# Four placement changes in a fused four-layer kernel: where shared-expert tiles, returned rows, a weight scaling and a row square stand

### What is the reference?

```
# L1_ffn: RANK = 8 factors (256 x 256); w_mix holds their sum, scaled by 8 ** -0.5
# L3_ffn, with xt the 2048 rows:
_, ids = jax.lax.top_k(bias_gate, TOPK)              # TOPK = 2 of 7
probs = softmax(gate where chosen, -inf elsewhere)
u = einsum('nh,ehi->eni', xt, Wup) + bup
g = silu(einsum('eni,eij->enj', u, Wgate) + bgate) * u
eo = einsum('enj,ejh->enh', g, Wdown) + bdown
out = einsum('ne,enh->nh', probs, eo)
out = out + (silu(su @ Wsg + bsg) * su) @ Wsd + bsd  # shared expert, su = xt @ Wsu + bsu
```

### What does the change do?

It does four things. All 16 shared tiles of the last mixture come ahead of the 38 slots (NS3 is 16). The first two groups of returned rows are weighed in after the loop over the items and not inside its last two steps. GpSimd scales w_mix two steps later, in the pair loop, after scaled_mean(14, NT). ScalarE's row_square(4) comes after norm3(0), as in the later steps of that loop.

```diff
-NS3 = 12
+NS3 = 16
@@ GpSimd
             scaled_mean(0, 12)
-            pool.wait_ge(sem("mix.sum"), NT)
-            pool.tensor_scalar(w_mix[:, :, :], w_mix[:, :, :], 8.0 ** -0.5, 1.0, ALU.mult, ALU.mult
-                               ).then_inc(sem("mix.sum"), 1)
             add_ffn0(NT - 1, 1)
...
                 elif k == 1:
                     dev2(14, False, False)
                     scaled_mean(14, NT)
+                    pool.wait_ge(sem("mix.sum"), NT)
+                    pool.tensor_scalar(w_mix[:, :, :], w_mix[:, :, :], 8.0 ** -0.5, 1.0, ALU.mult, ALU.mult
+                                       ).then_inc(sem("mix.sum"), 1)
@@ ScalarE
             for k in range(1, NT // 2 + 2):
-                if k == 2:
-                    row_square(4)
                 if k >= 2:
                     norm3(2 * k - 4)
-                if k < NT // 2 and k != 2:
+                if k < NT // 2:
                     row_square(2 * k)
                 if k >= 2:
                     rows_mix(2 * k - 4)
@@ VectorE
                 if 3 <= i < NT + N3:
                     hidden(i)
-                if i == NT + N3 - 1:
-                    returned(0)
-                if i == NT + N3:
-                    returned(1)
...
-            for g in range(2, NG):
+            for g in range(NG):
                 returned(g)
```

### Where does the old version spend its time?

How to read it: one execution, slowest core, us unless ns; L and a number is a source line. 1 busy time by engine, 2 the same in 40 slices (tenths; PEclk the granted TensorE clock), 3 DMA queues, 4 the chain that set the end, 5 groups by cost and what they waited for, 6 DMA issues and landing times. The chain is left out here.

```text
span 851.8 us, 15775 instructions
## 1 busy us (share of the span) xinstructions
PE 738.5 (87%) x4485; PEld 483.0 (57%) x4493; DVE 575.5 (68%) x1319; ACT 430.1 (51%) x952; POOL 354.8 (42%) x606
## 2 busy tenths in 40 slices
PE   4999887888785889889999978999998789999991
PEld 2555443444443557767788556566667356666661
DVE  6899897787765968772222475788877764444457
ACT  3666565777674444332577465666674132333320
POOL 4000652455647741277377463121213751333330
PEclk9999997999997889679999978999998999999996
DMA  7463209999608892536355362000005222222208
GB/s 268 152 220 104 68 7 297 288 261 294 167 1 318 302 292 61 198 106 193 99 163 151 100 194 66 21 20 20 14 2 174 99 94 66 86 87 85 75 22 296
DMA packets 90173, 117.80 MB, mean 138 GB/s; under 512 B 12213, under 2 KB 80472, under 8 KB 88810
## 3 DMA queue, kind: packets, MB, share of 16 engines
q1 hardware_dynamic: 82602, 99.80, 39.9%
q0 software_dynamic: 6768, 16.86, 5.6%
q10 hardware_dynamic: 720, 0.14, 0.1%
HBM read 56.09 MB, written 58.43 MB: 134 GB/s over the span
## 5 line engine op out<-in xcount | busy, mean ns | idle before, releaser
L936 ACT ACTIVATE probs_t<-ps 128x1024 f32<-128x1024 f32 x64 | 65.5, 1024 | 71.2 <-PE ps L1954 71.2
L1217 ACT ACTIVATE ctx_cols<-ctx_cols 128x256 f32<-128x256 f32 x54 | 22.5, 417 | 119.3 <-DVE ctx_cols L1801 119.3
L1365 DVE TENSOR_REDUCE row_max<-ps 128x8 f32<-128x1024 f32 x64 | 77.4, 1209 | 4.5 <-PE ps L1937 4.3
L1801 DVE TENSOR_TENSOR ctx_cols<-ps,ctx_rows 128x512 f32<-128x512 f32 x54 | 37.3, 691 | 63.3 <-PE ps L2435 63.0
L1371 DVE TENSOR_TENSOR work<-ps,row_max 128x1024 f32<-128x1024 f32 x64 | 76.9, 1202 | 1.2
L1954 PE MATMUL ps<-ident,work 128*128 128x128 f32 x512 | 69.2, 278 | 3.3 <-ACT work L930 1.4
L2435 PE MATMUL ps<-early,xt 128*128 x152 | 71.5, 593 | 0.0
L665 POOL DMA_INDIRECT y_rows<-ctx_cols,w2d x38 | 37.6, 990 | 80.4 <-DMA y_rows<-ctx_cols,w2d 47.1
L1954 PEld LDWEIGHTS ps<-ident,work 128*128 128x128 f32 x512 | 56.1, 141 | 16.6 <-ACT work L930 10.6
L2457 PEld LDWEIGHTS ps<-early,ctx_cols 128*128 128x128 f32 x216 | 41.2, 192 | 33.9 <-issue 24.0
L2457 PE MATMUL ps<-early,ctx_cols 128*128 (+1 forms) x216 | 56.3, 384 | 4.4 <-ACT ctx_cols L1222 4.4
(11 more groups left out here) (348 smaller groups left out, 1880.1 us busy)
## 6 DMA issues: line engine op xcount, KB each, us to landing
x_rows<-pad_row SPq DMA_DIRECT2D x1, 17415.0 KB, 72.9
work<-x_rows SPq DMA_DIRECT2D x77, 129.0 KB, 2.1
x_rows<-pad_row SPq DMA_DIRECT2D x1, 7740.0 KB, 36.5
x_rows<-pad_row SPq DMA_DIRECT2D x1, 7611.0 KB, 100.3
early<-in_w3st SPq DMA_DIRECT2D x8, 512.0 KB, 6.3
work<-y_rows SPq DMA_DIRECT2D x16, 256.0 KB, 3.0
early<-y_rows SPq DMA_DIRECT2D x8, 512.0 KB, 7.4
late<-in_w2u SPq DMA_DIRECT2D x1, 2304.0 KB, 8.9
```

The lines of the kernel that those rows point to most:

```text
L936: act.activation(probs_t[:, :, :], ps[:, 4:6, :], ACT.Copy).then_inc(sem("att.evac"), 1)
L1365: dve.tensor_reduce(row_max[:, u, 8 * c:8 * c + 8], scores(c), AX.X, ALU.max).then_inc(sem("att.max"), 1)
L1801: dve.tensor_tensor(s3[:, i % 2], bank(i % 2), b_up[:, e], ALU.add).then_inc(sem("m3.sum"), 1)
```

### What were the times without the change?

| | before |
|---|---|
| median of 3 runs | 848.23 us |
| lowest, highest | 844.75, 853.56 us |
| the profiled execution: time, span | 853.56, 851.8 us |
| mean granted TensorE clock | 0.932 |
| TensorE busy | 738.5 us (87%) |
| VectorE busy | 575.5 us (68%) |
| ScalarE busy | 430.1 us (51%) |
| GpSimd busy | 354.8 us (42%) |

### Faster or slower?

The edit cost 0.95% of the run time.

The kernel after takes 855.07 us (849.82 to 860.45, 12 runs) against 847.51 us (842.72 to 853.56, 12 runs): the ratio is 1.0095, 95% interval 1.0070 to 1.0119, so by the ratio 8.0 us more, between 5.9 and 10.1 (the medians alone differ by 7.6). The profiled executions hide this, as their spans are 851.7 us after and 851.8 us before: two executions of one kernel differ by as much, and the profiled one of the kernel before was the slowest of its 12 (853.56 us).

A forecast was written before the change was run, and what follows sets the result against it. The prediction took the last slot's result to set the end, not TensorE's last item: 5.9 - 2.0 - 0.6 = +3.3 us, plus 0.8 for the mix stage, +4.1 on 848.2; forecast 852.0 us, between 846.5 and 856.5.

The forecast's parts named there:

- The last slot's result: End of the last mixture: its scatter must precede the y_rows loads, so slots running 5.9 us later delay the end.
- The pause ahead of the first slot: Last mixture: TensorE's 3.19 us stand and the slow up behind it cost 5.3 us, filled by 11.2 us of shared steps.
- The shorter path behind the last item: End of the last mixture: up to down takes 5.3 us with no item behind, against 7.3 us, returning 2.0 us.
- Unbroken weighing: End of the last mixture: VectorE has no shared adds between the returned groups, which gives back 0.6 us.
- The mix stage: Pair loop: w_mix scaling (0.62 us) delays norm3(0), row_square(4) delays later steps about 1 us; net +0.8 us, at most 1.6.
- The other side: Last mixture: TensorE keeps full clock, slots start nearly on time, and the mix stage is smoother: 844 us.

### Why was the prediction right in its direction and half in size?

The main cause of the measured outcome, 8.0 us slower (5.9 to 10.1), is the order of the last mixture: all 16 shared tiles ahead of the 38 routed slots, of whose extra 11.2 us of work only 3.9 us fell into idle time. With this part of the change alone (and the returned rows behind the loop, which in the traces gave back 0.8 us or nothing) the kernel took 853.04 us against 846.96, by the ratio 5.4 us more (3.0 to 8.0), and its trace showed 5.8 us more from a fixed instruction before the change's reach to the end. The prediction forecast slower, by 4.1 us of which 3.3 in this stage. Its range of 846.5 to 856.5 held the 855.07 us near its upper end; at 10 us it was wide enough to hide that the sum was half of what was measured.

- *The last slot's result, not TensorE's last item, sets the end, and four shared tiles ran under its latency.* Right, and shown. From that result to the first returned row it is 8.9 us in both kernels, scatter, load and waits together. Before, TensorE worked until 0.2 us after the first returned row was taken up; after, VectorE stood 8.5 us and not 2.6. With 14 tiles first and 2 behind, the end came 4.1 us sooner than with 16 first in the traces, and the median was 849.81 us against 853.04. The scatter of the last slot was issued at 828.03 us and the loads behind it at 830.18, 2.15 us later; before the change this was 2.14 us, so the order of the tiles did not change it. The Trainium skill, DMA: Bandwidth & Descriptors, section "Anatomy of one DMA — SWDGE (gpsimd) path", puts the fixed cost of one such transfer at about 2.0 us, mostly the wait for the receipt of the write; by that the trace agrees.
- *The pause ahead of the first slot, and the item behind it that runs at a lower clock, give back 5.3 us of the 11.2.* This is the term that was mis-sized. They gave back 3.9: the first slot came 7.3 us later, not 5.9. Of the 1.4 us, 1.14 is a stall that the pause had hidden: a block of eight small VectorE operations that make the gates. With the pause filled, that block holds up ScalarE and TensorE; moved behind the loop, the first slot came 1.15 us sooner. The other 0.2 us is the usual pace that was taken off: both steps ahead of the first slot's up hold a turn of a slot's rows and take 3.02 us, where the prediction had 2.80 for one of them.
- *How steady this is.* In one of four traces with the old order the lower clock did not come: the item behind the pause took 1.88 us, not 3.14, and the first slot came 9.6 us behind the fixed instruction, where the other three have 11.1 to 11.2. From the fixed instruction to the end, these four show 156.9, 155.3, 157.0 and 157.2 us, on average 156.6; the two with the full new order 161.6 and 162.7. So the order costs about 5.5 us by six traces, where the two profiles alone give 4.8; the difference lies mostly in the last stretch of the second new trace, where the loads came late.
- *The shorter path behind the last item gives back 2.0 us.* 1.7 us. *Unbroken weighing gives back 0.6 us.* 0.8 us in the kernel after, and nothing (-0.3 us) with the last mixture's part alone, where the loads of the rows were slower and VectorE waited for them again.
- *The mix stage costs 0.8 us, at most 1.6: the weight scaling stands ahead of the first scale, and the row square left ScalarE's wait.* 1.1 us in the traces; with these two moves alone the timed difference was 1.8 us (-0.8 to +4.3), which does not shut out a larger cost. The account by parts was too simple: some 15 us on, the two delays still added up, but by tile 11 the scaling alone made 0.3 us, the square alone 0.2, both 1.1.
- *The other side, TensorE keeping its clock and the slots starting nearly on time.* The clock did hold: the up after the place of the pause took 1.88 us. It was worth 1.5 us and could not make up for 11.2 us of work ahead.

The parts add up to about 6.6 us (5.5 and 1.1) against a measured 8.0, inside its interval; whether the rest is more than the scatter of the executions is open.

### What carries over to other kernels?

Work that can stand on either side of a dependent chain is worth most where the longer wait is: count the idle time ahead of the chain and the latency behind it, in us, and split the work by both. Here none of the splits that were run (14 or 16 tiles ahead) beat the 12 ahead of the kernel before. Filling a pause also brings out whatever small work other engines had done in it, so list what ran under it before counting the whole pause as gain. And when one execution differs from the next by as much as the change moves, read two traces from a fixed instruction to the end of the stage and not from zero.

### What did the runs show of the hardware?

TensorE's granted clock between 300 and 550 us differed from execution to execution of the same code. The kernel after and the one with the mix stage's part alone have the same instructions up to the last mixture, and were granted 0.93 and 0.83 between 300 and 350 us. The times differed too. The kernel before and the one with the last mixture's part alone are the same up to the last mixture, and at 303 us their ScalarE was at the same point within 0.1 us; yet this one instruction came 5.6 us apart, first the kernel before:

```profile
542.96 0.38 ACT L941 ACTIVATE o_t<-ps 128x256 f32<-128x256 f32 x1
```

and with the last mixture's part alone:

```profile
537.35 0.38 ACT L941 ACTIVATE o_t<-ps 128x256 f32<-128x256 f32 x1
```

In the kernel after it started at 537.25 us, so that trace went from 0.8 us behind the kernel before at 303 us to 5.7 us ahead of it. That is nearly what the change cost elsewhere, and the profiled spans came out 0.1 us apart. The mean granted clock over this stretch was 0.89 before, 0.93 with the last mixture's part alone and 0.90 after, so the mean alone does not account for the times; what does is open.

Behind one and the same pause of 3.2 to 3.4 us, the up of TensorE's first item took 3.14, 1.88, 3.27 and 2.50 us in four traces, with a granted clock of 0.58, 1.00, 0.56 and 0.73 over it, between the two levels of 1.2 and 2.4 GHz (0.5 and 1). Where the up took 2.50 us, more of the low clock fell on the item's down, which took 1.91 us, against 1.50 behind the up of 3.14 us and 1.03 at full clock. The Trainium skill, TensorE: Matmul & The Clock Gate, section "Part 1: The HAM clock gate", subsection "What's actually happening", calls the number of slow matmuls at a kernel's start run-variable; these four traces show the like behind a pause inside a kernel.
